# Keys and values projected in four column tiles, with the key copies made through memory

### What is the reference?

```python
x = L0_attn_x
xn = _layernorm(x, axis=-1)
# attention: H = 32, HKV = 1, HD = 16
q = (x @ wq_w.T + wq_b).reshape(b, t, H, HD)
k = (x @ wk_w.T + wk_b).reshape(b, t, HKV, HD)
v = (x @ wv_w.T + wv_b).reshape(b, t, HKV, HD)
scores = einsum('bqhd,bkd->bhqk', q, k1) / sqrt(HD)      # causal
attn = einsum('bhqk,bkd->bqhd', softmax(scores), v1)
attn @ wo_w.T + wo_b
# feed-forward
gate = oct_ternary_linear(xp, w_gate); up = oct_ternary_linear(xp, w_up)
out = oct_ternary_linear(silu(gate) * up, w_down)
return x + attn + ffn
```

### Which lines change?

Keys and values are projected with one copy of the key weights: 32 stationary columns (16 keys, 16 values), in four column tiles, each for its own 256 tokens. One eviction and two full transposes replace two evictions and eight small transposes. The keys and values are stored to memory and the keys loaded six times into the bands of kfull. k_first, k_cast, k_rest and k_stack move to later places in their engines' orders.

```diff
-KV = BANDS + HD
+KV = 2 * HD
+KT = P // KV
+KN = TOK // KT
...
-        kvf = early[0:KV, 2 * D:2 * D + TOK]
+        kvt = sb("kvt", [P, KN])
+        kfull = early[0:BANDS, 2 * D:2 * D + TOK]
...
+        kv_dram = nc.dram_tensor("keys_values", [P, KN], FP32, kind="Internal").ap()
...
+            sp.wait_ge(kf_ready, 1)
+            sp.dma_start(kv_dram, kvt[:]).then_inc(kv_st, 16)
+            sp.wait_ge(kv_st, 16)
+            sp.wait_ge(xt_ready, NT)
+            for r in range(len(PAIRS)):
+                sp.dma_start(kfull[r * HD:(r + 1) * HD, :].rearrange("e (j t) -> e j t", j=KT),
+                             kv_dram.rearrange("(j e) t -> e j t", j=KT)[0:HD]).then_inc(kfull_ld, 16)
             store_low(0)
             store_low(1)
...
-            def kv_full(b):
-                act.wait_ge(k_ready, b + 1)
-                nc.scalar.activation(kvf[:, b * T:(b + 1) * T], ps[0:KV, 6 + b, :], ACT.Identity,
-                                     bias=bkv_sb[:, 0:1]).then_inc(kf_ready, 1)
+            def kv_full():
+                act.wait_ge(k_ready, 1)
+                nc.scalar.activation(kvt[:], ps[:, 6, 0:KN], ACT.Identity, bias=bkv_sb[:, 0:1]).then_inc(kf_ready, 1)
 
             def k_first():
-                act.wait_ge(kf_ready, B)
-                nc.scalar.activation(kfirst, kvf[0:BANDS], ACT.Copy).then_inc(k1_ready, 1)
+                act.wait_ge(kfull_ld, 16 * len(PAIRS))
+                act.wait_ge(q_ready, B * DC)
+                nc.scalar.activation(kfirst, kfull, ACT.Copy).then_inc(k1_ready, 1)
...
-            for b in range(B):
-                kv_full(b)
+            kv_full()
...
             sigmoid(0, 0, P)
             q_second(0)
-            k_first()
             hidden_high(0, 0, P)
             sigmoid(0, 1, P)
             q_second(1)
-            k_cast()
             hidden_high(0, 1, P)
+            k_first()
...
                         q_second(B * m + b)
+                    if B * m + b == 4:
+                        k_cast()
                     expand_down(B * m + b)
...
-            def v_copy(b):
-                dve.wait_ge(v_ready, b + 1)
-                nc.vector.tensor_copy(v_sb[:, b * TT:(b + 1) * TT, 0:HD],
-                                      ps[:, 4, b * TT * HD:(b + 1) * TT * HD].rearrange("p (t d) -> p t d", t=TT)).then_inc(vsb_ready, 1)
+            def v_copy():
+                dve.wait_ge(v_ready, 1)
+                nc.vector.tensor_copy(v_sb[:].rearrange("p (j i) e -> p j i e", j=KT)[:, :, :, 0:HD],
+                                      ps[:, 4, 0:KN].rearrange("p (i j e) -> p j i e", j=KT, e=KV)[:, :, :, HD:KV]).then_inc(vsb_ready, 1)
...
             hidden(0, 0, P, first=True)
-            k_rest()
             negatives(2)
...
                     if B * m + b == 2:
-                        for a in range(B):
-                            v_copy(a)
-                    if B * m + b == 3:
+                        v_copy()
+                        k_rest()
+                    if B * m + b == 5:
                         k_stack()
...
-            def project_kv(b):
+            def project_kv():
                 for c in range(DC):
-                    last = nc.tensor.matmul(ps[0:KV, 6 + b, :], wkv_sb[:, c, :], xnT[:, c, b * T:(b + 1) * T],
-                                            start=c == 0, stop=c == DC - 1)
+                    for j in range(KT):
+                        last = nc.tensor.matmul(ps[j * KV:(j + 1) * KV, 6, 0:KN], wkv_sb[:, c, :], xnT[:, c, j * KN:(j + 1) * KN],
+                                                start=c == 0, stop=c == DC - 1)
                 last.then_inc(k_ready, 1)
 
-            def transpose_v(b):
-                for i in range(TT):
-                    at = b * TT + i
-                    last = nc.tensor.transpose(ps[:, 4, at * HD:(at + 1) * HD], kvf[BANDS:KV, at * P:(at + 1) * P],
-                                               identf[BANDS:KV, BANDS:KV])
+            def transpose_v():
+                for i in range(KN // P):
+                    last = nc.tensor.transpose(ps[:, 4, i * P:(i + 1) * P], kvt[:, i * P:(i + 1) * P], identf[:])
                 last.then_inc(v_ready, 1)
...
-        "wkvT": np.concatenate([a["attn_wk_w"].T] * len(PAIRS) + [a["attn_wv_w"].T], 1),
+        "wkvT": np.concatenate([a["attn_wk_w"].T, a["attn_wv_w"].T], 1),
```

More of the change, by code:

```diff
@@ L109, in build @@
         bq_sb = sb("bq_sb", [P, DC])
-        bkv_sb = sb("bkv_sb", [KV, 1])
+        bkv_sb = sb("bkv_sb", [P, 1])
         bo_sb = sb("bo_sb", [P, D])
@@ L179, in build @@
             sem("k_ready"), sem("kf_ready"), sem("k1_ready"), sem("kr_ready"), sem("kc_ready"), sem("kstack_ready"))
-        v_ready, vsb_ready = sem("v_ready"), sem("vsb_ready")
+        v_ready, vsb_ready, kv_st, kfull_ld = sem("v_ready"), sem("vsb_ready"), sem("kv_st"), sem("kfull_ld")
         wsum_ready, wsum_act, total_ready, schain, scales_ready = (sem("wsum_ready"), sem("wsum_act"), sem("total_ready"),
@@ L539, in k_rest @@
                 dve.wait_ge(k1_ready, 1)
-                nc.vector.scalar_tensor_tensor(out=krest, in0=kfirst, scalar=bands_sb[:, 0:1], in1=kvf[0:BANDS],
+                nc.vector.scalar_tensor_tensor(out=krest, in0=kfirst, scalar=bands_sb[:, 0:1], in1=kfull,
                                                op0=ALU.mult, op1=ALU.add).then_inc(kr_ready, 1)
@@ L730, in _ @@
             dve.wait_ge(q_ready, B * DC)
-            dve.wait_ge(k_ready, B)
+            dve.wait_ge(k_ready, 1)
             dve.wait_ge(xhi_ready, B * DC)
@@ L811, in _ @@
             pe.wait_ge(thr_ready, 2)
-            for b in range(B):
-                project_kv(b)
+            project_kv()
             def hidden(m, b, rows, first=False):
@@ L846, in transpose_down @@
                     pe.wait_ge(qr_ready, B * DC)
-                    pe.wait_ge(kf_ready, B)
-                    pe.wait_ge(vsb_ready, B)
+                    pe.wait_ge(vsb_ready, 1)
                 if m >= 4:
@@ L949, in _ @@
                 hidden(0, b, P, first=True)
-            pe.wait_ge(kf_ready, B)
+            pe.wait_ge(kf_ready, 1)
             pe.wait_ge(q1_ready, DC + 3)
             pe.wait_ge(qr_ready, DC + 3)
-            for b in range(B):
-                transpose_v(b)
+            transpose_v()
             for m in range(1, MF):
@@ L1029 @@
         "wqT": a["attn_wq_w"].T,
-        "wkvT": np.concatenate([a["attn_wk_w"].T] * len(PAIRS) + [a["attn_wv_w"].T], 1),
+        "wkvT": np.concatenate([a["attn_wk_w"].T, a["attn_wv_w"].T], 1),
         "woT": a["attn_wo_w"].T.reshape(DC, 2, GH, HD, D).transpose(0, 2, 1, 3, 4).reshape(D, D),
         "bq": a["attn_wq_b"].reshape(DC, P).T,
-        "bkv": np.concatenate([a["attn_wk_b"]] * len(PAIRS) + [a["attn_wv_b"]]).reshape(KV, 1),
+        "bkv": np.concatenate([a["attn_wk_b"], a["attn_wv_b"]] * KT).reshape(P, 1),
         "bo": a["attn_wo_b"],
```

### Where does the old version spend its time?

How to read it: one execution, slowest core, us unless ns; L and a number is a source line. 1 busy time by engine, 2 the same in 40 slices (tenths; PEclk the granted TensorE clock), 3 DMA queues, 4 the chain that set the end, 5 groups by cost and what they waited for, 6 DMA issues and landing times.

```text
span 335.4 us, 5064 instructions
## 1 busy us (share of the span) xinstructions
PE 321.6 (96%) x1899; PEld 153.9 (46%) x1899; DVE 223.2 (67%) x376; ACT 163.0 (49%) x283; POOL 102.2 (30%) x137
## 2 busy tenths in 40 slices
PE   7799999999999999899999999999999999999966
PEld 2445444445554445445444544544454455434422
DVE  3679975995456865786688668866876677750123
ACT  1536178777433333665546544644464446444410
POOL 4110004758444444323213311331233123222210
PEclk9999999999999999999999999999999999999998
DMA  7951100363000000011011101101110110100003
GB/s 229 401 215 33 45 17 32 101 186 122 3 0 3 0 0 2 3 49 30 23 50 50 33 19 52 47 21 32 50 48 21 31 50 1 35 33 0 35 31 125
DMA packets 16793, 18.94 MB, mean 56 GB/s; under 512 B 3937, under 2 KB 13153, under 8 KB 16769
## 3 DMA queue, kind: packets, MB, share of 16 engines
q1 hardware_dynamic: 15568, 18.09, 16.4%
q10 hardware_dynamic: 1200, 0.53, 0.6%
HBM read 13.23 MB, written 5.37 MB: 55 GB/s over the span
## 4 chain that ended last, share of the span: by engine, by line
PE 78%; DVE 9%; issue 4%; ACT 4%; DMA 2%; SPq 2%; POOL 0%; POOLq 0%; DVEq 0%; ACTq 0%
PE ps L835 16%; PE ps L866 10%; PE ps L926 10%; PE ps L915 9%; PE ps L893 9%; PE ps L775 8%; PE ps L943 7%; DVE negm L675 4%; PE ps L889 4%; PE ps L781 2%; DMA x_sb<-x 2%; SPq L237 2%; DVE xnT L705 1%; PE ps L852 1%; PE ps L766 1%
## 5 line engine op out<-in xcount | busy, mean ns | idle before, releaser
L675 DVE TENSOR_REDUCE negm<-ps 128x4 f32<-128x1024 f32 (+2 forms) x96 | 99.0, 1041 | 24.0 <-PE ps L893 23.8
L835 PE MATMUL ps<-xhl,mgu 128*128 128x512 f16 (+1 forms) x352 | 78.9, 379 | 0.0
L493 ACT ACTIVATE mgu<-ps 128x512 f32<-128x512 f32 x80 | 47.6, 597 | 44.9 <-PE ps L915 43.5
L493 ACT ACTIVATE early<-ps 128x512 f32<-128x512 f32 x80 | 47.3, 597 | 41.2 <-PE ps L915 39.8
L915 PE MATMUL ps<-raw,kstack 98*128 98x512 bf16 x160 | 60.2, 381 | 1.6 <-ACT early L493 1.5
L893 PE MATMUL ps<-kstack,raw 96*128 96x256 bf16 (+3 forms) x256 | 56.2, 299 | 0.0
L866 PE MATMUL ps<-mdT,hbuf 128*128 128x512 f16 (+1 forms) x176 | 52.5, 379 | 0.0
L835 PEld LDWEIGHTS ps<-xhl,mgu 128*128 128x128 f16 (+1 forms) x352 | 34.5, 100 | 38.5 <-issue 0.6
L889 PE MATMUL ps<-maskq,identb 128*128 128x128 bf16 (+2 forms) x176 | 42.9, 244 | 1.1 <-DVE negm L675 0.7
L338 POOL TENSOR_SCALAR_AFFINE_SELECT mgu<-mgu 128x512 f32<-128x512 f32 x32 | 20.4, 637 | 67.4 <-ACT mgu L493 67.2
L338 POOL TENSOR_SCALAR_AFFINE_SELECT early<-early 128x512 f32<-128x512 f32 x32 | 20.4, 637 | 64.8 <-ACT early L493 64.6
(11 more groups left out here) (89 smaller groups left out, 301.7 us busy)
## 6 DMA issues: line engine op xcount, KB each, us to landing
raw<-q_parts SPq DMA_DIRECT2D x96, 64.0 KB, 2.3
x_sb<-x SPq DMA_DIRECT2D x4, 512.0 KB, 9.6
q_parts<-hbuf SPq DMA_DIRECT2D x8, 256.0 KB, 2.2
out<-x_sb SPq DMA_DIRECT2D x8, 256.0 KB, 2.0
early<-wqT SPq DMA_DIRECT2D x1, 1024.0 KB, 9.1
wo_sb<-woT SPq DMA_DIRECT2D x1, 1024.0 KB, 16.7
q_parts<-hbuf SPq DMA_DIRECT2D x8, 128.0 KB, 1.7
raw<-wg SPq DMA_DIRECT2D x1, 680.0 KB, 10.4
```

What stands on the lines that cost most here:

```text
L493: nc.scalar.activation(dst, ps[:, 4 + s % 2, :].rearrange("p (h q) -> p h q", h=GH), ACT.Exp, scale=float(HD) ** -0.5).then_inc(exp_ready, 1)
L675: nc.vector.tensor_reduce(negm[:, g % 2, heads[0]:heads[-1] + 1, t], src, axis=AX.X, op=ALU.max, negate=True).then_inc(rows_used, 1)
L835: last = nc.tensor.matmul(ps[0:rows, bank, :], w[:, c, m * P:m * P + rows], xh[:, c, t], start=c == 0 and h == 0, stop=c == DC - 1 and h == 1)
```

### What were the times without the change?

| | us |
|---|---|
| median of 2 runs | 339.63 |
| the two runs | 337.23, 342.04 |
| profiled execution, its own time | 337.13 |
| its span in the trace | 335.4 |
| PE busy | 321.6 (96%) |
| DVE busy | 223.2 (67%) |
| ACT busy | 163.0 (49%) |
| POOL busy | 102.2 (30%) |
| granted TensorE clock, mean | 0.995 |

### What was predicted before the run?

TensorE was taken to bound the kernel around the change. Of 2.8 us gained there, about 2.0 us would become a longer wait at L852 and 0.8 us stay, giving 337.8 us, between 335 and 341.

### Did it help?

Change in run time: +0.82%.

| | before | after |
|---|---|---|
| median, us | 337.85 (29 runs) | 340.14 (30 runs) |
| lowest to highest, us | 335.58 to 342.11 | 339.18 to 345.54 |
| profiled execution, its own time, us | 337.13 | 339.81 |
| its span, us | 335.4 | 338.1 |
| PE busy, us | 321.6 | 317.8 |

The ratio to the kernel before is 1.0082, with a 95% interval of 1.0059 to 1.0105: the change made the kernel slower by 0.8%. Ratios are taken over the fast runs of both kernels (those within 1.5% of the kernel's fastest), so they differ a little from the quotients of the medians. The times of the kernel before come in steps of roughly 1.5 to 2.7 us.

A forecast was written before the change was run, and what follows sets the result against it.

The forecast's parts named there:

- Four column tiles shrink the projection: Key and value matmuls on TensorE: 7.0 us should shrink to about 1.8 us, 5.2 us saved.
- TensorE comes to the first turn of the down weights 3.05 us earlier: At the first hidden unit, after waits for VectorE and ScalarE: TensorE gains about 2.5 us, 2.8 with V.
- The prediction's sum for them: Store and six key loads after 50.1 us: roughly 7.5 us, so the copies are there near 57.6 us.
- The strongest way to the other side: Late transfers, or loads delaying query-part stores: wait grows 3 us beyond the gain, about 341 us; slower overall given 0.03.
- Summed along VectorE, md is ready near 75.2 us: Expanded down weights ahead of L852: ready near 75.2 us instead of 75.97, so 0.8 us of gain stays.
- the 1.27 us of the old one: VectorE, in front of the last md expansion: k_cast and k_stack move there, given as 1.27 us.
- Behind L852 TensorE is dense to the end, so this carries through: From L852 to the kernel's end: the remaining 0.8 us gain reaches the end, with kstack in time at 92 us.

### Why was the prediction wrong?

The prediction said 337.8 us, 0.8 us gained; the kernel went from 337.85 to 340.14 us, ratio 1.0082 (1.0059 to 1.0105). The time lies within the range that was given, and the move within 2%, but the sign was missed. The range held the time by its width of 6 us; the account behind it was of a gain.

**The main cause.** VectorE's step that stacks the keys (k_stack, 1.55 us) was moved in front of its last four expansions of the down weights (the operations that finish these weights before TensorE turns, that is transposes, them), for which TensorE already waited 0.68 us. With the keys still projected in tiles and copied through memory, and this one step moved behind the expansions, TensorE's wait ahead of its first turn fell from 4.61 to 0.25 us and the kernel took 334.89 us, ratio 0.990 (0.985 to 0.995) to the kernel before. With the old projection, no transfers, and only the four steps on the keys at their new places, it took 345.23 us, ratio 1.0235 (1.0172 to 1.0297). So with the tiles and the transfers the kernel is about 5 us faster than with the new order alone, part of it through a higher clock; the new order took more than that away.

**What was right.** Four column tiles shrink the projection from 7.03 to 1.93 us (1.8 was said). Waits of 1.55 us for VectorE and 0.80 us for ScalarE's expansion take part of it back, and TensorE comes to the first turn of the down weights 3.05 us earlier (2.8 was said). The transfers do not bind. The prediction's sum for them has a slip: 2.3 + 6 x 0.43 + 2.3 is 7.2 us and not 7.5 us, which nothing else rests on. The store was issued at 49.68 us and the last of the six loads at about 54.1 us, the step that reads the copies started at 56.36 us (the prediction had them there near 57.6 us) without idle time, and ScalarE's idle time ahead of its casts of the query parts, ended by their stores, fell from 2.0 to 0.2 us. The strongest way to the other side was put at 341 us, close to the time, but by late transfers, which did not happen.

**The step that failed: "Summed along VectorE, md is ready near 75.2 us".** md, the expanded down weights, was ready at 76.81 us. (For the kernel before the prediction has 75.97 us, where the turn starts at 75.99 us.) The prediction does not give the terms of this sum, and it nowhere names GpSimd. What it missed is the last four expansions: they started at 73.16 us, and at the 1.36 us that they took in the kernel before, md would have been ready at 74.5 us, even earlier than forecast. Shifted by k_stack, they met three GpSimd operations in a row (72.80 to 76.58 us) and took 3.65 us, 2.29 us more. In the kernel with k_stack behind them they ended before the first of these three began, and took 1.06 us. With one GpSimd addition taken away beside them, k_stack still in front, they took 2.61 us. k_stack itself took 1.55 us in its new place, where the prediction had the 1.27 us of the old one. This is a hold-up of whole operations: one expansion takes 0.25 us at its shortest and 1.30 us at its longest in the changed kernel, about the length of one GpSimd operation (1.15 to 1.44 us). The Trainium skill, page "SBUF — State Buffer", section "SBUF: two separate sides", says that VectorE, in its two-port modes, and GpSimd lock a shared port pair for a whole instruction, while the other blocks; the trace agrees with that picture, with 0.25 us becoming 1.30 us, and four expansions that end 0.2 us behind the third GpSimd operation.

**What the sum left out: the clock.** "Behind L852 TensorE is dense to the end, so this carries through" was said of the gain (L852 is the turn of the down weights). In the profiled execution the full clock did not carry through. Behind the idle stretch of 4.61 us the granted clock stood at 0.50 to 0.54 for about 3.5 us (1.2 GHz instead of 2.4), and the turn and the 16 matmuls behind it took 1.68 us longer. With 20 extra matmuls in that stretch the clock stayed at 1.00 and the second turn (the next transposes of these weights, behind those 16 matmuls) started at 81.18 instead of 82.68 us. So in this profile the wait cost more than its own length: of the 2.56 us lost by the second turn 0.88 us is lateness and 1.68 us is clock. What the clock costs in the median is not shown: with these 20 matmuls the kernel took 339.92 us, ratio 1.0047 (1.0006 to 1.0089), which overlaps the interval of the changed kernel, and its profile has a low clock at a later place. A cost in the tiles or transfers themselves is ruled out as the main cause by the two runs of 334.89 and 345.23 us.

### What carries over to other kernels?

When work is moved off one engine's path, look at which of its operations another engine waits for, and put nothing ahead of those: here 1.55 us in front of four expansions cost 4.3 us and a slow clock, and with the same step behind them the wait was 0.25 us. Price a short VectorE operation by what GpSimd does in the time slot it is moved to, not by its duration in the slot that it leaves. And look behind an idle stretch of a dense TensorE for a slow one: here 4.61 us idle were followed by 1.68 us of slower matmuls in the profile.

### What did the runs show of the hardware?

The same short idle stretch was followed by the full clock in some profiles and by the low clock in others. In every profile but the one where it is filled, TensorE is idle for 1.52 us at the start of the score columns (138.2 to 139.8 us in the kernel before), while ScalarE loads the table for the exponents.

```profile
139.75 0.39 PE L915 MATMUL ps<-raw,kstack 98*128 98x512 bf16 x1 [1.52 <-ACT early L493]
```

In the kernel before, the clock was 1.00 behind it in the profiled execution; in the kernel with 20 matmuls in the earlier stretch it was 0.56 and 0.59 from 142 to 146 us. With k_stack behind the expansions and 7 extra matmuls in this gap, nine executions lay between 332.09 and 334.21 us, against 332.16 to 338.52 us in ten without the 7 matmuls, on another chip on which the kernel before spread alike. What is left of the spread has a candidate in the wait of 2.58 us ahead of the last output matmuls, which every profile has: windows of the kernel before show the low clock behind it, and those of the kernel with the 7 matmuls do not. The 8 matmuls behind it took 5.26 us in the one and 3.70 us in the other.

```profile
326.96 5.26 PE L943 MATMUL ps<-wo_sb,xnT 128*128 128x512 f32 x8 [2.58 <-DVE xnT L705]
```

```profile
327.00:330.00 3.00, 3.00 (x4) 1.45 (x5) 0.69 (x1) 0.00 (x0) 0.00 (x0) 0.50 0.00 0
```

```profile
324.00:327.00 3.00, 3.00 (x8) 1.29 (x8) 1.65 (x3) 0.00 (x0) 0.00 (x0) 1.00 0.14 55
```

The first two rows are the kernel before, the third is the kernel with the 7 matmuls, each just behind that wait. Filling this last wait was not tried.

A VectorE cast of 128x16 can wait for several GpSimd operations in a row. It took 0.17 us in most of its 16 uses, 0.82 us where it started beside one GpSimd operation, and 2.63 us where two more followed that one at once; there it ended with the last of the three.
